# A four-layer cross-attention stack: the order of a phase's steps on five engines, spread context products, memset sides and paced loads

**Profile.** The page is one execution under the profiler, slowest core; times in us unless marked ns, Lnnn a source line. Parts: engine busy times, 40 slices in busy tenths (PEclk is TensorE's granted clock), DMA queues, the critical chain, the costliest instruction groups (busy, mean ns, idle before and its releaser), DMA issues.

```text
span 374.1 us, 16651 instructions; the slowest of 8 cores (368.5 to 374.1 us)
## 1 busy us (share of the span) xinstructions
PE 306.7 (82%) x7104; PEld 221.9 (59%) x7104; DVE 262.5 (70%) x691; ACT 223.9 (60%) x531; POOL 180.5 (48%) x355
## 2 busy tenths in 40 slices
PE   2787798888888888889888878889898988787784
PEld 1354465556666676656655655677676666566573
DVE  2375676677777878955888987787887899775421
ACT  2333356558887884354454237789987544788632
POOL 2324245517556554132343355877776463745222
PEclk9999999999999999999999899999999999999959
DMA  6999100000000000000000000000000000000000
GB/s 162 320 324 267 51 4 3 4 2 4 2 4 3 3 4 4 4 2 4 4 3 4 4 2 4 2 4 2 4 3 4 4 3 5 9 11 9 16 10 14
DMA packets 5832, 12.02 MB, mean 32 GB/s; under 512 B 1152, under 2 KB 3840, under 8 KB 5632
## 3 DMA queue, kind: packets, MB, share of 16 engines
q1 hardware_dynamic: 4896, 10.75, 9.5%
q10 hardware_dynamic: 864, 0.21, 0.3%
HBM read 10.44 MB, written 0.52 MB: 29 GB/s over the span
## 4 chain that ended last, share of the span: by engine, by line
PE 50%; ACT 27%; DVE 10%; issue 5%; DMA 3%; POOL 3%; SPq 1%; DVEq 0%; ACTq 0%; POOLq 0%
PE ps_scores_t L811 10%; ACT probs L629 10%; PE ps_back L752 8%; PE ps_hidden L718 7%; ACT gelu L623 7%; PE ps_back L697 6%; ACT L629 6%; PE ps_scores L682 5%; DVE row_max L995 3%; DMA w_ctx<-in_w_ctx 3%; DVE shifted L1000 3%; PE ps_hidden L801 2%; PE ps_back L732 2%; DVE x L944 2%; PE ps_hidden L792 2%
## 5 line engine op out<-in xcount | busy, mean ns | idle before, releaser
L629 ACT ACTIVATE probs<-ps_scores_t 128x512 f32<-128x512 f32 x112 | 66.9, 597 | 96.1 <-PE ps_scores_t L811 95.6
L995 DVE TENSOR_REDUCE row_max<-ps_scores 128x8 f32<-128x512 f32 x112 | 76.1, 680 | 26.9 <-PE ps_scores L682 26.5
L1000 DVE TENSOR_TENSOR shifted<-ps_scores,row_max 128x512 f32<-128x512 f32 x112 | 77.5, 692 | 3.9
L811 PE MATMUL ps_scores_t<-ident,shifted 128*128 128x128 f32 x448 | 72.6, 285 | 4.8 <-ACT probs L629 3.2
L811 PEld LDWEIGHTS ps_scores_t<-ident,shifted 128*128 128x128 f32 x448 | 48.4, 141 | 29.6 <-issue 26.6
L697 PE MATMUL ps_back<-w_qo,attn_t 128*128 128x128 f32 x112 | 27.7, 330 | 27.3 <-ACT attn_t L577 24.4
L500 POOL TENSOR_TENSOR k_slots<-k_self,slot_mask 128x512 f32<-128x512 f32 x24 | 25.0, 1042 | 43.4 <-ACT k_self L587 34.0
L697 PEld LDWEIGHTS ps_back<-w_qo,attn_t 128*128 128x128 f32 x112 | 17.1, 192 | 39.9 <-ACT attn_t L577 34.6
L682 PE MATMUL ps_scores<-k_slots,q_rows 32*32 32x256 f32 x1792 | 40.5, 390 | 0.0
L732 PE MATMUL ps_back<-w_mlp,gelu 128*128 128x128 f32 x192 | 28.4, 293 | 13.3 <-ACT gelu L623 12.1
L623 ACT ACTIVATE gelu<-ps_hidden,vecs 128x128 f32<-128x128 f32 x96 | 27.4, 368 | 15.4 <-PE ps_hidden L718 15.4
(11 more groups left out here) (100 smaller groups left out, 547.0 us busy)
## 6 DMA issues: line engine op xcount, KB each, us to landing
v_ctx<-in_c_sides SPq DMA_DIRECT2D x8, 576.0 KB, 18.0
w_mlp<-in_w_mlp SPq DMA_DIRECT2D x3, 512.0 KB, 17.5
rows<-in_rows SPq DMA_DIRECT2D x1, 1024.0 KB, 14.9
w_qo<-in_w_qo SPq DMA_DIRECT2D x7, 128.0 KB, 17.6
ctx_t<-in_ctx SPq DMA_DIRECT2D x1, 512.0 KB, 8.6
w_ctx<-in_w_ctx SPq DMA_DIRECT2D x1, 512.0 KB, 10.7
out<-x SPq DMA_DIRECT2D x8, 64.0 KB, 1.6
w_self<-in_w_self SPq DMA_DIRECT2D x3, 128.0 KB, 14.8
```

The source lines that it names most:

```text
L629: nc.scalar.activation(probs[:, 4 * u:4 * u + 4, :], ps_scores_t[:, :] .rearrange("p (h t) -> p h t", t=P), ACT.Exp, scale=SCALE).then_inc ...
L811: ins = nc.tensor.transpose(ps_scores_t[:, q * P:(q + 1) * P], shifted[:, n % 2, u, q * P:(q + 1) * P], ident[:, :])
L995: v.tensor_reduce(row_max[:, HALF_HEADS * u:HALF_HEADS * (u + 1)].rearrange("p (g s) -> p g s", s=SLOTS), half(ps_scores, u), AX_X, ALU.ma ...
L1000: v.tensor_tensor(shifted[:, n % 2, u, :].rearrange("p (g s k) -> p g s k", s=SLOTS, k=LEN), half(ps_scores, u), row_max[:, HALF_HEADS * u ...
```

**Old kernel.**

- time, median of 3 (lowest to highest): 374.22 us (373.42 to 374.36)
- the profiled execution's own time: 375.95 us
- its span on the slowest core (all cores 368.5 to 374.1): 374.1 us
- busy TensorE, VectorE, ScalarE, GpSimd: 306.7, 262.5, 223.9, 180.5 us
- chain that ended last: TensorE, ScalarE, VectorE: 50%, 27%, 10%
- mean granted TensorE clock, by core: 0.982 to 0.995

**Task.**

```python
def attend(q, k, v, mask):                       # per head, all in f32
    s = q @ k.T / sqrt(8) + mask
    return softmax(s) @ v

def L0(x, ctx):                                  # L3 alike, with biases and tanh gelu
    x = x + attend(*split(ln(x) @ Wqkv), causal) @ Wo1 + bo1
    x = x + attend(ln(x) @ Wq, ctx @ Wk, ctx @ Wv, 0) @ Wo2 + bo2
    return x + gelu(ln(x) @ W1 + b1) @ W2 + b2
def L1(x, ctx):
    return x + attend(rope(rms(x) @ Wq), rope(ctx @ Wk), ctx @ Wv, 0) @ Wo
def L2(x, ctx):
    x = ln(x + attend(*split(x @ Wqkv), causal & keys) @ Wo1 + bo1)
    x = ln(x + attend(x @ Wq, ctx @ Wk, ctx @ Wv, keys) @ Wo2 + bo2)
    return ln(x + gelu(x @ W1 + b1) @ W2 + b2)
```

**Change tried.** The steps of a phase are put in another order on TensorE, ScalarE, VectorE and GpSimd, with one order for phases with an up product and one for those without. Where a phase has two context products, one goes before the values and one to the end, and the products begin in phase 3 instead of phase -1. The constant columns beside the context's values, loaded before, are made by GpSimd (zeros, in phases 0 to 3) and VectorE (ones, in phase 4). Only the first row of biases is loaded at once; the other rows and the later weights are issued when the scores of a phase are ready. The masks with the key mask are made in phase 8. The diff is cut; steps that only keep their place are left out.

```diff
-CTX_STEPS_OF = {-1: 2, 0: 1, 1: 1, 2: 1, 3: 1, 4: 1, 5: 1, 6: 1, 7: 1, 8: 2, 9: 1, 10: 1, 22: 1, 23: 1, 24: 1, 25: 1}
+CTX_STEPS_OF = {3: 2, 4: 2, 5: 1, 6: 1, 7: 2, 8: 2, 9: 2, 10: 2, 19: 1, 22: 2, 24: 1}
...
 # sync: loads
-                for s in range(2):
-                    load_ctx_sides(s)
-                sp.dma_start(rows[:, :, :], ...).then_inc(rows_loaded, 16)
...
+                sp.wait_ge(scores_ready.sem, scores_ready.at(0))
+                sp.dma_start(rows[:, 1:, :], ...).then_inc(rows_loaded, 16)
                 for j in PHASES:
+                    if 0 < j < LAYERS:
+                        sp.wait_ge(scores_ready.sem, scores_ready.at(j))
+                        load_attention_weights(j)
+                    if STREAMS <= j < STREAMS + len(MLP):
+                        sp.wait_ge(scores_ready.sem, scores_ready.at(j))
+                        load_mlp_weights(j - STREAMS)
...
 # gpsimd (was: expand, mlp_post root, pre root, attention_bias, mlp_post_norm_end, post root, mlp_norm_end, mlp_bias)
+                    if has_mlp(j + MLP_UP):
+                        inverse_root(pre, pre_norm)
+                        expand(j + EXPAND)
+                        mlp_norm_end(out_n)
+                        inverse_root(mlp_n, mlp_post_norm)
+                        attention_bias(j)
+                        mlp_post_norm_end(mlp_n)
+                        inverse_root(out_n, post_norm)
+                        mlp_bias(out_n)
+                    else:
+                        expand(j + EXPAND)
+                        inverse_root(pre, pre_norm)
+                        inverse_root(out_n, post_norm)
+                        attention_bias(j)
...
+                    if 0 <= j < STREAMS // 2:
+                        clear_ctx(2 * j)
+                        clear_ctx(2 * j + 1)
...
 # scalar (both kinds of phase)
-                        exps(j - 1, 1)
                         copy_attention(j + OUT)
+                        exps(j - 1, 1)
                         copy_turned(j)
+                        for i in ctx_steps_of(j)[:-1]: copy_ctx(i)
                         gelus(j + MLP_UP)                # only with an up product
                         exps(j, 0)
                         copy_rows(j + QKV)
+                        for i in ctx_steps_of(j)[-1:]: copy_ctx(i)
...
 # tensor
-                    mlp_down(j + MLP_OUT); scores(j); transposes(j - 1, 1); turn_attention(j + OUT); turns(j)
-                    project(j + OUT); values(j + VALUES); mlp_up(j + MLP_UP); transposes(j, 0); qkv(j + QKV)
-                    for i in ctx_steps_of(j): make_ctx(i)
+                    if has_mlp(j + MLP_UP):
+                        scores(j); turn_attention(j + OUT); mlp_down(j + MLP_OUT); transposes(j - 1, 1); turns(j)
+                        project(j + OUT); mlp_up(j + MLP_UP)
+                        for i in ctx_steps_of(j)[:-1]: make_ctx(i)
+                        values(j + VALUES)
+                        for i in ctx_steps_of(j)[-1:]: make_ctx(i)
+                        transposes(j, 0); qkv(j + QKV)
+                    else:
+                        mlp_down(j + MLP_OUT); scores(j); turn_attention(j + OUT); transposes(j - 1, 1); turns(j)
+                        project(j + OUT)
+                        for i in ctx_steps_of(j)[:-1]: make_ctx(i)
+                        values(j + VALUES); transposes(j, 0); qkv(j + QKV)
+                        for i in ctx_steps_of(j)[-1:]: make_ctx(i)
...
 # vector (with an up product pre_norm_begin also goes before mlp_residual)
-                    for u in range(HALVES):
-                        maximum(j, u)
-                        shift(j, u)
-                    mlp_post_norm_end(mlp_n); pre_norm_end(pre); residual(out_n)
+                    maximum(j, 0); maximum(j, 1)
+                    shift(j, 0); pre_norm_end(pre); shift(j, 1)
+                    mlp_post_norm_end(mlp_n); residual(out_n)
```

More of the change, by code:

```diff
@@ L260, in build @@
         sides_cleared = sem("sides_cleared")
+        ctx_cleared = sem("ctx_cleared")
         self_sides = sem("self_sides")
-        ctx_sides = [sem(f"ctx_sides{s}") for s in range(STREAMS)]
+        ctx_sides = sem("ctx_sides")
         slots_ready = sem("slots_ready")
@@ L398, in _ @@
                 sp.dma_start(x[:, FIRST_LOAD:, :], a["x"][:, FIRST_LOAD:, :]).then_inc(x_loaded[1], 16)
+                sp.dma_start(rows[:, 0:1, :], a["rows"][0:1].unsqueeze(0).to_broadcast([P, 1, DIM])).then_inc(first_row_loaded, 16)
                 sp.dma_start(ctx_t[:, :, :], a["ctx"]).then_inc(ctx_loaded, 16)
                 sp.dma_start(w_ctx[:, :, :, :], a["w_ctx"]).then_inc(ctx_w_loaded, 16)
-                for s in range(2):
-                    load_ctx_sides(s)
[L403 to L409, removed]
-                for j in PHASES:
+                sp.wait_ge(scores_ready.sem, scores_ready.at(0))
+                sp.dma_start(rows[:, 1:, :], a["rows"][1:].unsqueeze(0).to_broadcast([P, N_ROWS - 1, DIM])).then_inc(rows_loaded, 16)
+                for j in PHASES:
+                    if 0 < j < LAYERS:
[4 more added lines that the diff above has]
+                        load_mlp_weights(j - STREAMS)
                     if exists(j + MLP_OUT) and layer_of(j + MLP_OUT) == L3_CROSS:
@@ L470, in attention_bias @@
                     if n == 0:
+                        pool.wait_ge(first_row_loaded, 16)
+                    if n == L0_CROSS * STREAMS:
                         pool.wait_ge(rows_loaded, 16)
@@ L513, in _ @@
                     mlp_n, out_n, pre = j + MLP_OUT, j + OUT, j + STATS
[L514 to L529, removed]
+                    if has_mlp(j + MLP_UP):
+                        if has_pre_norm(pre):
+                            inverse_root(pre, pre_norm)
+                        if exists(j + EXPAND):
+                            expand(j + EXPAND)
+                        if exists(out_n) and layer_of(out_n) in MLP_PRE_NORM:
+                            mlp_norm_end(out_n)
+                        if exists(mlp_n) and layer_of(mlp_n) in MLP_POST_NORM:
+                            inverse_root(mlp_n, mlp_post_norm)
+                        if exists(j):
+                            attention_bias(j)
+                        if exists(mlp_n) and layer_of(mlp_n) in MLP_POST_NORM:
+                            mlp_post_norm_end(mlp_n)
+                        if exists(out_n) and layer_of(out_n) in POST_NORM:
+                            inverse_root(out_n, post_norm)
+                        if has_mlp(out_n):
+                            mlp_bias(out_n)
+                    else:
+                        if exists(j + EXPAND):
+                            expand(j + EXPAND)
+                        if has_pre_norm(pre):
+                            inverse_root(pre, pre_norm)
+                        if exists(out_n) and layer_of(out_n) in POST_NORM:
+                            inverse_root(out_n, post_norm)
+                        if exists(j):
+                            attention_bias(j)
+                        if exists(mlp_n) and layer_of(mlp_n) in MLP_POST_NORM:
+                            inverse_root(mlp_n, mlp_post_norm)
+                        if has_mlp(out_n):
+                            mlp_bias(out_n)
+                        if exists(mlp_n) and layer_of(mlp_n) in MLP_POST_NORM:
+                            mlp_post_norm_end(mlp_n)
+                        if exists(out_n) and layer_of(out_n) in MLP_PRE_NORM:
+                            mlp_norm_end(out_n)
@@ L606, in copy_ctx @@
                     if kind == CTX_V:
-                        act.wait_ge(ctx_sides[part], 16)
+                        act.wait_ge(ctx_sides, N_SIDES)
                         for e in range(2):
@@ L633, in _ @@
                 for j in PHASES:
-                    if exists(j - 1):
-                        exps(j - 1, 1)
[L636 to L639, removed]
-                    if has_mlp(j + MLP_UP):
-                        gelus(j + MLP_UP)
[L642 to L648, removed]
+                    if has_mlp(j + MLP_UP):
+                        if exists(j + OUT):
+                            copy_attention(j + OUT)
+                        if exists(j - 1):
+                            exps(j - 1, 1)
+                        if turns_of(j):
+                            copy_turned(j)
+                        for i in ctx_steps_of(j)[:-1]:
+                            if not ctx_roped(i):
+                                copy_ctx(i)
+                        gelus(j + MLP_UP)
+                        if exists(j):
+                            exps(j, 0)
+                        if exists(j + QKV) and not is_rope(j + QKV):
+                            copy_rows(j + QKV)
+                        for i in ctx_steps_of(j)[-1:]:
+                            if not ctx_roped(i):
+                                copy_ctx(i)
+                    else:
+                        if exists(j + OUT):
```

(180 more changed lines are left out.)

17 lines of the change are left out of this document (5 added, 12 removed).

**After the run.** New time over old: 0.9318, so faster.

The changed kernel takes 349.05 us (347.94 to 349.84, median of 4); the kernel before took 374.29 us in the same series. The ratio is 0.9318, 95% interval 0.9283 to 0.9352: 25.2 us less. The profiled execution took 349.13 us, with a span of 347.3 us on its slowest core, at a mean granted clock of 0.980 (0.982 in the profile before).

A forecast was written before the change was run, and what follows sets the result against it. TensorE was taken to stand on the chain in most phases, held up twice by ScalarE, with VectorE pacing post-norm phases. Gains of 15, 3, 13.6, 2.4 and 3.5 us sum to 37.5; about 5 returned leaves 342 us, range 331 to 357.

The forecast's parts named there:

- Plain phases: 27 phases without an up product: attention turned and copied earlier, so the projection no longer waits; 0.55 us each, 15 us.
- the wait of 0.83 us: Plain phase of 4.3 us: chain from second transposes through second exponential and attention copy to the projection.
- Phases with an up product: Values go behind the up product, projection into the wait: 0.85 us in 16 phases, 0.3 us in eight middle ones.
- Post norms: Eight phases paced by VectorE: a shorter GpSimd operation beside the 1.05 us normalisation gains 0.4 us each, 3 us.
- Start: First scores no longer wait until 17.66 us behind two context products and their load; products moved to phase 3; 3.5 us.
- The 5 us put back for new waits: Whole kernel: new in-order waits, VectorE's above all, return about 5 us of the summed gain.
- The way to end slower that was named: VectorE bounds all 24 up-product phases, adding 0.5 us each; GpSimd's clears eat the start's gain; 380 us, slower 0.06.

**Why the prediction was right in direction and range, and what in it failed.**

The kernel took 349.05 us where 342 was forecast (331 to 357), 25.2 us less instead of 32. Phase j here runs from the first transposes of unit j-1 to those of unit j, and the times of phases are of one profiled execution each.

**The main cause.** The new orders of steps, all four engines together, take ScalarE's and GpSimd's results out of the way of the engine that needs them. With the orders alone on the old loads and places, the 55 phases from the first unit's transposes to the last's took 309.0 us, against 329.9 us before and 307.1 us with the whole change: 20.9 of its 22.8 us there. The rest, 4.1 us, comes from the earlier start. The whole kernel with the orders alone took 358.36 us, 15.9 less than before (the span of its profiled execution is 18.3 us shorter). At the start it is 2.4 us later than before, as the new order puts the first projections, too, behind the wait for the context's load. No single engine carries the gain: TensorE's and ScalarE's order put back in the phases with an up product costs 8.9 us, in the others 7.3, VectorE's 7.8, GpSimd's 10.5, which is 34.5 us in sum (33.4 by the ratios to the kernel before), more than the whole change gains. VectorE's and GpSimd's orders have to fit each other: in phases 39 to 42, with VectorE's alone put back, GpSimd stands idle for VectorE's statistics, 1.04 us a phase, and with GpSimd's alone put back VectorE stands idle for GpSimd's root, 1.21 us a phase. Either way these phases take 7.5 to 7.9 us, more than the 7.1 before the change.

**Plain phases: the step that failed most.** The forecast put 0.55 us in each of 27 phases without an up product, 15 us, because TensorE and ScalarE stood on their chain. Measured: 3.0 us in the first ten, 2.8 in the eight of phases 19 to 26, 1.7 in the eight of phases 43 to 50, 7.5 us in all. The term left VectorE out. In phases 20 to 22, from which the wait of 0.83 us was read, VectorE was busy for 12.42 of 12.91 us before the change; with ScalarE's wait gone VectorE's own steps are the chain in the first two, and the three phases take 13.84 us, longer than before (13.42 with the new orders alone, without a context product that was moved there). In phases 47 to 50 VectorE was busy for 11.30 of 12 us before: they took 4.04 us each before, 4.04 with the old order of TensorE and ScalarE in the changed kernel, and 4.03 on average in the changed kernel. Where VectorE had slack (13.79 us busy of the 23.83 of phases 23 to 26 before) the step holds better: the new orders alone shorten phases 24 to 26 by 0.41 us each, and the rest of the gain there comes from context products moved to other phases. In phases 8 to 10, two value products of the context in a phase put ScalarE's copies of 0.59 and 0.66 us on the chain again; lines of the changed kernel's chain of waits (start us, us, what):

```profile
59.26 1.04 PE ps_hidden L840 x8
...
60.32 0.59 ACT v_ctx L635
...
60.92 0.66 ACT v_ctx L635
...
61.72 0.30 PE ps_hidden L872
```

The turned attention (L872) uses the same bank as the context product, and the order that puts it ahead of the transposes makes them wait for both copies as well. Such phases take 6.1 us.

**Phases with an up product: mechanism right, size off.** The forecast was 0.85 us in 16 phases and 0.3 in the middle eight, 16.0 us; measured were 2.9 us in L0's stage, 3.9 in L2's and 3.4 in L3's with the drain, 10.3 us. The mechanism held: the values left the loop of gelu, table load and exponentials. In L3 phases 53 to 55 went from 6.95 to between 5.95 and 6.10 us, as forecast; but the stage's first phase grew from 5.68 to 5.94 us, and the drain behind phase 55, with the last up products, gained nothing (23.4 us before, 23.5 after). In L0 they went only to between 6.35 and 6.47 us, because VectorE came onto the chain (residual after the values, then the normalised attention, for which the down product and the transposes wait), and the stage's first phase grew from 6.09 to 7.01 us. In L2 the gain was above the forecast; it hangs on all four engines' orders (those of TensorE and ScalarE put back cost 3.5 us there, VectorE's 5.2, GpSimd's 4.4), and the forecast put the gain from those of VectorE and GpSimd at nothing there.

**Post norms: mechanism right, size under.** Forecast were 3 us for the eight phases, from a normalisation that no longer stands beside GpSimd's expansion; measured were 4.9 us. The step went from 1.05 to 0.47 us, 0.58 us in each phase where 0.4 was forecast, and GpSimd's old order put back costs 4.4 us there. The Trainium skill's page "SBUF — State Buffer", section "SBUF: two separate sides", says that VectorE and GpSimd share one pair of SBUF ports as an exclusive lock, held for a whole instruction, where a VectorE operation uses both pairs. The trace agrees: the step ends 0.08 us after the GpSimd operation that began before it, be that one of 0.46 us or, in the kernel before, of 1.04 us.

**Start: right, then partly given back.** Forecast were 3.5 us; the first transposes come 4.1 us earlier, since the first scores no longer wait for a load of 10.7 us. Phase 1 gives 1.8 us back: four transposes still took 1.05 us at 24 us in the changed kernel, where they took 0.66 us at 21 us before, behind 3.8 us of context products. That the products' absence is the reason is not shown: with the new orders alone, on the old places, the first transposes took 0.65 us at 23 us, but phase 1 was as long (7.11 us), at a granted clock of 0.65 in its first 2.8 us.

**The 5 us put back for new waits** were too few: plain phases fell short by 7.5 us and those with an up product by 5.7, against 2.5 us more than forecast from the start and the post norms. That the time still lay in the forecast range owes to these 5 us and to the width of the range, not to the plain phases' term, which came to half. The way to end slower that was named, VectorE as the bound in the phases with an up product, came true in part: VectorE is on their chain now, but the phases still became shorter.

What stays open: the memset sides, the paced loads and the new places of the products were not priced one by one. Old places with the new memsets cost 17 us; the trace shows 7.5 us lost at the start and 13.1 in phases 3 to 5, where the products meet GpSimd's clears, and part of it won back later. The three old parts together under the new orders cost 9 to 10 us. And no run put VectorE's and GpSimd's orders back together.

**What to carry to other kernels.**

Before a wait on the chain is priced, look at the busy share of every other engine in the same stretch: an engine that is busy for 11.30 or 12.42 of some 12 or 13 us takes the pace over at once, and the wait is worth at most what that engine leaves idle. The orders of two engines that hand results to and fro are one choice, to be changed together; tried one at a time, a good order can look bad. In a software pipeline, compare phase by phase from one fixed step: it shows at once which kinds of phase paid.

**What the runs showed of the hardware.**

A normalisation on VectorE (128x128 f32, SBUF to SBUF) takes 0.35 us by itself, 0.47 us beside a GpSimd operation of 0.46 us, 1.05 us beside one of 1.04 us; each time it ended 0.08 us after the GpSimd operation that had begun before it. Beside two memsets of about 1 us in a row it lasted until the second was over, though it began during the first: 1.84 us from 29.54 us in the changed kernel, with memsets from 29.25 to 31.30 us. In one run it took 2.38 us, where an operation of 0.45 us ran ahead of the two. The two maxima, which read PSUM, took 1.29 us beside the expansion of 1.04 us as they did without it. And the records show a granted clock of 1.00 from 10 to 26 us after the change, though the same four transposes take 1.05 us there and 0.59 us later; the column alone does not show when TensorE came to its pace.
